# Message stage of a graph network kernel: the first layer's source half copied out by ScalarE, the destination rows added onto it by accumulating gathers

### What is the reference?

```python
hi, hj = h[ei], h[ej]                       # ei = src, ej = dst; the rows ahead are a layer norm of x
x = jnp.concatenate((hi, hj, d2), axis=-1)
msg = jax.nn.silu(x @ mW1 + mb1)            # first layer: source half + destination half + weight column
msg = _layer_norm(msg, ln_g, ln_b)
msg = jax.nn.silu(msg @ mW2 + mb2)
agg = jax.ops.segment_sum(msg, ei, num_segments=h.shape[0])
```

### What does the change do?

ScalarE copies pair m - LV from PSUM into `bg` and counts it in `pre_sb`. GpSimd waits for that count and then gathers the destination rows with `compute_op=ALU.add`, onto what lies in `bg`. VectorE's addition is gone, and the first Silu waits for the gather instead. The later lags are two steps longer (LP 1 to 3, LS 2 to 4, LX 4 to 6, LC 5 to 7, LM 8 to 10, LZ 9 to 11, LG 10 to 12, LD 11 to 13), and the indices of the gathers are copied for two pairs at a time, behind a wait for the Silu that has used the rows of the older indices' gathers.

```diff
--- before.py
+++ after.py
@@ -46,7 +46,7 @@
 CH = G * CT
 SPARE = KQ * P
 TABP = -(-G // P)
-LD = 11
+LD = 13
 PADT = 32
 PADD = 16 + 2 * LD
 MAGIC = float(0x5f3759df)
@@ -1018,7 +1018,7 @@
 
 
         RE, RB, RS, RT, RO, RQ = 4, 8, 8, 4, 2, 8
-        LP, LS, LX, LC, LM, LZ, LG = 1, 2, 4, 5, 8, 9, 10
+        LV, LP, LS, LX, LC, LM, LZ, LG = 1, 3, 4, 6, 7, 10, 11, 12
         NB8 = 4
         NEWTON = 3
         LINKS = 6 + 3 * NEWTON
@@ -1095,12 +1095,13 @@
                     def gather(m):
                         r = m.mod(RB)
                         if m.mod(2) == 0:
-                            wait_apart(pool, idx_st, max(1, m.c // 2 - 1) if isinstance(m.it, int) else m.per(2, 1, -1), passed_pool)
-                        wait_apart(pool, pe_steps, m.of(1, 1 - RB + LX), passed_pool)
+                            wait_apart(pool, idx_st, m.per(2, 1, 1), passed_pool)
+                        wait_apart(pool, pre_sb, m.of(1, 1), passed_pool)
                         for u in range(2):
                             c = (r * 2 + u)
                             pool.indirect_dma_start(bg[:, r, u, :], None, dstd,
-                                                    bass.IndirectOffsetOnAxis(ap=stage_i[:, c:c + 1], axis=0)).then_inc(gath[r], 16)
+                                                    bass.IndirectOffsetOnAxis(ap=stage_i[:, c:c + 1], axis=0),
+                                                    compute_op=ALU.add).then_inc(gath[r], 16)
 
                     def step(m):
                         if m.within(n_pairs):
@@ -1117,7 +1118,7 @@
                         n = min(2 * pairs, 2 * (n_pairs - m.c)) if isinstance(m.it, int) else 2 * pairs
                         v.tensor_copy(stage_i[:, c:c + n], rec[:, bass.ds(m.of(2), n), 1].bitcast(i32)).then_inc(idx_st, 1)
 
-                    stage_idx(Step(0, RB, 0), 6)
+                    stage_idx(Step(0, RB, 0), 2)
                     regs = [v.alloc_register(f"block_of_tile{j}") for j in range(16)]
                     offs = [None] * 16
                     aggf = agg[:, :, :].rearrange("p t f -> p (t f)")
@@ -1183,7 +1184,7 @@
                         if m.mod(8) == 0:
                             v.load(regs, tabdve[0:1, bass.ds(m.of(2, PADD - 2 * LD), 16)])
                             offs[:] = [v.snap(r, min_val=0, max_val=(BK - 1) * D) for r in regs]
-                        p, g, z = m - LP, m - LD, m - LZ
+                        g, z = m - LD, m - LZ
                         norms(m, 0)
                         if isinstance(m.it, int) and m.c < AC:
                             v.memset(agg[:, m.c * (BK // AC):(m.c + 1) * (BK // AC), :], 0.0).then_inc(agg_clear, 1)
@@ -1193,11 +1194,6 @@
                         if g.within(n_pairs):
                             add_sums(g, 0)
                         norms(m, 1)
-                        if p.within(n_pairs):
-                            r, s = p.mod(RB), p.mod(2)
-                            dve.wait_ge(gath[r], p.per(RB, 32, 32))
-                            v.tensor_tensor(bg[:, r].rearrange("p u n -> p (u n)"), ps[:, 1 + s, :],
-                                            bg[:, r].rearrange("p u n -> p (u n)"), ALU.add).then_inc(pre_sb, 1)
                         norms(m, 2)
                         if z.within(n_pairs):
                             s = z.mod(2)
@@ -1208,8 +1204,9 @@
                                                               scalar=rstd[:, z.mod(RQ), u:u + 1], in1=b2c[:, :],
                                                               op0=ALU.mult, op1=ALU.add)
                             last.then_inc(z_sb, 1)
-                        if m.mod(2) == 1 and (m + 5).within(n_pairs):
-                            stage_idx(m + 5, 2)
+                        if m.mod(2) == 1 and (m + 1).within(n_pairs):
+                            wait(dve, s_ready, m.of(1, -5))
+                            stage_idx(m + 1, 2)
                         norms(m, 3)
                         if g.within(n_pairs):
                             add_sums(g, 1)
@@ -1229,6 +1226,10 @@
                 def _(act):
                     def step(m):
                         wait(act, pe_steps, m.of(1, 0))
+                        a = m - LV
+                        if a.within(n_pairs):
+                            nc.scalar.activation(bg[:, a.mod(RB)].rearrange("p u n -> p (u n)"), ps[:, 1 + a.mod(2), :],
+                                                 ACT.Copy).then_inc(pre_sb, 1)
                         a = m - LC
                         if a.within(n_pairs):
                             nc.scalar.activation(sT[:, a.mod(RT)].rearrange("p u k n -> p (u k n)"), ps[:, 3 + a.mod(2), :],
@@ -1243,7 +1244,7 @@
                             last.then_inc(sq_done, 1)
                         a = m - LP
                         if a.within(n_pairs):
-                            act.wait_ge(pre_sb, a.of(1, 1))
+                            act.wait_ge(gath[a.mod(RB)], a.per(RB, 32, 32))
                             wait(act, nrm, a.per(NB8, LINKS, -LINKS))
                             for u in range(2):
                                 last = nc.scalar.activation(sa[:, a.mod(RS), u], bg[:, a.mod(RB), u], ACT.Silu,
```

### Where does the old version spend its time?

The page is one execution under the profiler, slowest core; times in us unless marked ns, Lnnn a source line. Parts: engine busy times, 40 slices in busy tenths (PEclk is TensorE's granted clock), DMA queues, the critical chain, the costliest instruction groups (busy, mean ns, idle before and its releaser), DMA issues. The chain is left out here.

```text
span 2590.8 us, 61471 instructions
## 1 busy us (share of the span) xinstructions
PE 2381.4 (92%) x15228; PEld 2046.8 (79%) x15229; DVE 1980.5 (76%) x6333; ACT 1717.7 (66%) x5993; POOL 1366.5 (53%) x1343
## 2 busy tenths in 40 slices
PE   4399999699999999999999999999999989729997
PEld 4288888478888888888888888888888878628886
DVE  7899998477777777777777777777777767856553
ACT  2777777477777777777777777777777745723432
POOL 2068888465555555555555555555555311567566
PEclk8699999899999999999999999999999999859998
DMA  7111111333333333333333333333335562346675
GB/s 158 48 33 36 33 32 36 104 109 102 106 100 103 103 100 106 101 102 104 99 106 101 101 104 99 106 100 102 105 117 117 72 189 82 137 174 209 208 120 64
DMA packets 154006, 267.36 MB, mean 103 GB/s; under 512 B 35152, under 2 KB 103342, under 8 KB 151779
## 3 DMA queue, kind: packets, MB, share of 16 engines
q0 software_dynamic: 64656, 147.39, 21.6%
q1 hardware_dynamic: 89245, 118.71, 17.0%
HBM read 215.87 MB, written 75.13 MB: 112 GB/s over the span
## 5 line engine op out<-in xcount | busy, mean ns | idle before, releaser
L1102 POOL DMA_INDIRECT work<-dst_half,stage_i x848 | 812.2, 958 | 756.5 <-PE ps L1310 582.2
L1293 PE MATMUL ps<-W2c,work 128*128 128x256 f32 x3392 | 803.7, 380 | 0.0
L1293 PEld LDWEIGHTS ps<-W2c,work 128*128 128x128 f32 x3392 | 612.8, 190 | 71.0
L1128 DVE TENSOR_TENSOR agg<-agg,ps 125x256 f32 x848 | 354.2, 418 | 254.9 <-PE ps L1310 247.2
L1234 ACT ACTIVATE work<-ps 128x512 f32<-128x512 f32 x424 | 251.9, 594 | 352.1 <-PE ps L1310 352.0
L1310 PE MATMUL ps<-work 128*125 128x256 f32 x1696 | 435.2, 379 | 1.3 <-ACT work L1255 1.3
L1249 ACT ACTIVATE work<-work 128x256 f32<-128x256 f32 x848 | 341.3, 404 | 54.3 <-DVE work L1155 50.4
L1207 DVE SCALAR_TENSOR_TENSOR work<-ps,work,b2c 128x256 f32<-128x256 f32 x848 | 368.4, 476 | 0.0
L1284 PE MATMUL ps<-ablk,work 128*128 x2544 | 351.0, 275 | 15.1 <-DVE work L1176 9.7
L543 POOL DMA_INDIRECT edge_records<-stage,work x208 | 274.3, 1319 | 141.0 <-PE ps L977 80.1
L1241 ACT ACTIVATE work<-work 128x256 f32<-128x256 f32 x848 | 340.8, 406 | 0.3
(11 more groups left out here) (299 smaller groups left out, 3353.2 us busy)
## 6 DMA issues: line engine op xcount, KB each, us to landing
work<-tile_sources SPq DMA_DIRECT2D x106, 250.0 KB
work<-dst_half,stage_i POOLq DMA_INDIRECT x848, 2.8
first_choice_tokens<-pad_rows SPq DMA_DIRECT2D x100, 128.5 KB
work<-first_choice_tokens SPq DMA_DIRECT2D x28, 258.0 KB, 3.8
work<-second_choice_tokens SPq DMA_DIRECT2D x28, 258.0 KB, 3.2
work<-first_choice_tokens SPq DMA_DIRECT2D x28, 256.0 KB
second_choice_tokens<-pad_rows SPq DMA_DIRECT2D x100, 64.5 KB
update_node_half<-work SPq DMA_DIRECT2D x25, 250.0 KB, 2.2
```

The source lines that it names most:

```text
L1102: pool.indirect_dma_start(bg[:, r, u, :], None, dstd, bass.IndirectOffsetOnAxis(ap=stage_i[:, c:c + 1], axis=0)).then_inc(gath[r], 16)
L1128: v.tensor_tensor(d, d, ps[0:NB, (7, 0)[a.mod(2)], u * D:(u + 1) * D], ALU.add).then_inc(agg_add, 1)
L1293: last = t_.matmul(ps[:, 5 + s, u * D:(u + 1) * D], sT[:, a.mod(RT), u, k], W2c[:, k], start=(k == 0), stop=(k == KC - 1))
```

### How long did it take before?

| what | value |
|---|---|
| time, median of 3 runs | 2594.64 us (2592.84 to 2596.77) |
| the profiled execution | 2592.81 us, span 2590.8 us |
| mean granted TensorE clock | 0.957 |
| TensorE busy (matmul) | 2381.4 us, 92% |
| VectorE busy | 1980.5 us, 76% |
| ScalarE busy | 1717.7 us, 66% |
| GpSimd busy | 1366.5 us, 53% |
| gather of the message stage (L1102) | 848 instructions, 958 ns each, 2.8 us from issue to landing |
| addition of the source half (L1199) | 424 instructions, 683 ns each |
| message stage | about 505 to 2087 us |

### What did the forecast say?

The prediction took GpSimd to become the message stage's bound by a hair, at 3.72 us a pair against TensorE's 3.68. It summed 2594.6 + 16 (steady part) + 5 (start) to about 2615 us, range 2598 to 2650 us.

### Faster or slower?

The kernel now needs 1.7% more time.

The changed kernel takes 2637.61 us (median of 4 runs, 2636.78 to 2638.92) beside 2593.74 us for the kernel before, a ratio of 1.0171 with a 95% interval of 1.0159 to 1.0184: 43.9 us slower.

A forecast was written before the change was run, and what follows sets the result against it.

The forecast's parts named there:

- TensorE sets the pace before, so relief for VectorE gains nothing: Message stage: TensorE needs 3.68 us a pair and others wait, so dropping VectorE's 0.68 us addition gains nothing.
- ScalarE's extra 0.59 us a pair fits: ScalarE, message stage: one more 128x512 copy, 0.59 us a pair, fits into 0.84 us of idle time a pair.
- GpSimd becomes the bound if an accumulating gather costs what the accumulating scatters of the last stage do, 1.55 us: GpSimd, message stage: at 1.55 us plus 0.31 us between, two gathers take 3.72 us a pair, just over TensorE's 3.68.
- 3.72 us a pair against 3.68, so 16 us: Message stage's steady part: GpSimd's 3.72 us a pair against TensorE's 3.68 over 424 pairs adds some 16 us.
- About 5 us at the start, for the first gather waiting for the first copy and the first Silu for its landing: Start of the message stage: first gather waits for the first copy, first Silu for the gather's landing; about 5 us added.
- The two added steps of lag are mostly filled with work that had to be done anyway: Start of the message stage: two more lag steps are mostly filled with necessary TensorE work; no separate time was added.
- The transfers keep up: DMA queues, message stage: estimated 2.2 us a pair; three lag steps, about 11 us, cover some 7 us of issue plus landing.
- a doubt whether adding into SBUF costs more than the scatter into DRAM: Accumulating gathers: if reading and adding into SBUF costs more than the scatter into DRAM, the loss is several times larger.

### Why the direction was right and the size wrong

**Main cause.** An accumulating gather keeps GpSimd busy for 1.55 us where a plain one takes 0.95 us, with 0.30 us between two of either kind. A pair of tiles has two of them. At 1.56 us on average and with the gaps they make 3.75 us, more than the 3.68 us that TensorE needs for its matmuls. GpSimd became the bound of the message stage. The kernel before with nothing changed but `compute_op=ALU.add` on its gathers took 2632.4 us against 2593.9, which is 38.5 of the 43.9 us; the changed kernel with its gathers plain again took 2597.3 us. The direction was forecast by this mechanism. What failed is the size of both terms of the sum, 16 us for the steady part (29.0 measured) and 5 us for the start (13.1 measured).

**It is a threshold.** With one of the two gathers accumulating, GpSimd has 1.55 + 0.99 + 2 x 0.30 = 3.14 us a pair, below 3.68. Then it had about 0.54 us of waiting a pair, and from the first to the last message sum it took 1547.1 us as against 1547.9 before. The kernel took 2603.1 us, 9.7 us more than before, and those lie outside the steady part. In the steady part only what an engine needs beyond the bound's 3.68 us is paid.

The steps of the forecast, one by one:

- *TensorE sets the pace before, so relief for VectorE gains nothing*: right. VectorE's busy time fell by 186 us and no time came back; with the addition gone from VectorE and plain gathers, the steady part took 1546.6 us, as good as the 1547.9 of before.
- *ScalarE's extra 0.59 us a pair fits*: right. With that copy on VectorE instead, the kernel took 2636.5 us, about the same as with it on ScalarE (2637.6). With it on ScalarE and plain gathers the kernel was within 3.5 us of before.
- *GpSimd becomes the bound if an accumulating gather costs what the accumulating scatters of the last stage do, 1.55 us*: right, to the hundredth: 1552 ns median. This was the reading that carried the forecast.
- *3.72 us a pair against 3.68, so 16 us*: mis-sized, 29.0 us. It was taken from the typical duration. The mean is what counts for an engine without slack: 1563 ns, since some gathers take up to 1.8 us. From 560 us to near the stage's end the gathers follow each other at 3.749 us a pair (558.6 to 2099.3 us, 822 intervals), where it was 3.682 before (559.3 to 2048.5 us, 809 intervals). (3.749 - 3.682) x 424 = 28 us, and the trace has 29.0 us between the first and the last message sum (1576.9 against 1547.9). The forecast came from a difference of two nearly equal rates, 0.04 us, and 0.03 us more on one of them nearly doubles it.
- *About 5 us at the start, for the first gather waiting for the first copy and the first Silu for its landing*: mis-sized, 13.1 us. The time from the stage's first copy of indices to the first message sum went from 33.9 to 47.0 us. What the forecast counted is there and of its size: the first Silu came 5.8 us later. What it put at nothing is the pace while the pipeline fills, another 7.3 us. TensorE has little to do in a step then, so GpSimd's pace is the pace: the Silus of the first nine pairs came 3.70 us apart, most of them waiting for their gather, where they had been 2.46 us apart. In single profiled executions, the accumulation alone on the kernel before made the start 6.4 us longer, and the changed kernel with plain gathers has it 5.4 us longer, which together are most of the 13.1. The longer lags alone made it 6.7 us longer, in an execution that was slow for its kernel (2601.2 us, median 2597.1).
- *The two added steps of lag are mostly filled with work that had to be done anyway*: right where TensorE is the bound; the kernel before with the longer lags alone took 2597.1 us against 2593.9, ratio 1.0011, so the lags cost about 3 us that the forecast did not count. Under GpSimd's bound, the difference between the changed kernel (2637.6) and the one with accumulation alone (2632.4) is about 5 us, for the lags and the chain of copy, gather and Silu together; how it splits between these two was not tried.
- *The transfers keep up*: right. The software queue's share of the 16 engines' time rose from 24.1% to 50.5% (900 to 1100 us), and issue to landing from 2.8 to 4.3 us. ScalarE's first Silu then waited for a landing now and then (119 us of these waits in 1000 us), but GpSimd hardly waited for anything, so these are gathers that were issued late. With half of the gathers accumulating, the landing was 3.8 us and the steady part as fast as before.

The rest, 2.4 us, lies ahead of the changed stage and is of the size by which its start differs between the kernels run (503.9 to 507.6 us).

So the sum was 16 + 5 = 21 us where 29 + 13 = 42 us were measured in the stage, by a mechanism that was named. The range reached to 2650 us for another reason, a doubt whether adding into SBUF costs more than the scatter into DRAM. It does not (1552 against 1549 ns), so it is luck that the measured 2637.6 us lies inside the range.

The Trainium skill, "DMA: Bandwidth & Descriptors", section "SWDGE vs HWDGE vs iDMA", says that accumulating during a transfer can only be asked for from GpSimd, whose software builds a pair of descriptors for each piece. The trace agrees in that the price of the accumulation appears on GpSimd, 0.6 us more per instruction; that its software spends it on descriptors is an inference from the page, no run here looks inside the instruction. The same page's section "Anatomy of one DMA — SWDGE (gpsimd) path" calls the generation of descriptors a small and variable part of a transfer's fixed time. Here the instruction that gathers 128 rows by index took 0.95 us plain and 1.55 us accumulating, and the latter set the pace of a stage. So far as this time goes into descriptors it was not small, and the measurement decides.

### What carries over to other kernels?

An addition moved into a gather is paid on the engine that issues the gather, so add it up there: duration of the accumulating form (from any place in the profile that has one) plus the gap between two instructions, times their number, against the bound's time for the same piece of work. Where the two come within a few per cent, take the mean duration, not the typical one, and expect the filling of the pipeline to run at the new bound's pace as well. If half of the transfers can stay plain, the load may stay under the threshold and cost nothing in the steady part; here 9.7 us outside it remained, of which about 3.5 us are there with all gathers plain as well (2597.3 us).

### What did the runs show of the hardware?

The rows moved are the same, but the accumulating gathers are cut up more finely. The DMA queues of the kernel before and then after, 900 to 1100 us (packets, MB, share of the 16 engines' time; median us from issue to landing):

```profile
q0 software_dynamic: 5232, 14.29, 24.1%
...
work<-dst_half,stage_i POOLq DMA_INDIRECT x109, 2.8
```

```profile
q0 software_dynamic: 15363, 13.99, 50.5%
...
work<-dst_half,stage_i POOLq DMA_INDIRECT x108, 4.3
```

For about the same bytes there are 2.9 times as many packets (2.7 KB each before, 0.9 KB after) and twice the queue time. The issue time of 1.55 us is the same for a gather into SBUF as for the scatter into DRAM of the last stage (1549 ns median there, 1552 ns here).

Over the whole kernel the same queue moved the same bytes in these packets, before, with one of two gathers accumulating, and after:

```profile
q0 software_dynamic: 64656, 147.39, 21.6%
```

```profile
q0 software_dynamic: 105360, 147.39, 30.0%
```

```profile
q0 software_dynamic: 146064, 147.39, 36.3%
```

That is 40,704 more packets for 424 accumulating gathers and 81,408 more for 848: 96 more for each, exactly. A gather brings 128 rows of 1 KB. One packet for every row, where plain gathers have one for four rows, would give these 96 (128 - 32); that is an estimate from the counts, as no view shows a single packet. 0.6 us more for 96 more packets would be about 6 ns each, an estimate as well; that the packets are what the time goes into is not shown.
